# First layer's residual: eight DVE operations from PSUM instead of a DVE multiplication and a POOL addition

### What does this kernel compute?

```python
# layer 0, per image; xf is (4096, 64)
f, g, hh = xf @ wf + bf, xf @ wg + bg, xf @ wh + bh     # 8, 8, 64 channels
attn = softmax(einsum('bnk,bmk->bnm', g, f), axis=-1)
x = gamma * einsum('bnm,bmc->bnc', attn, hh) + x        # the sum that the change is about
# layer 1, per image
q, k, v = x @ Wq + bq, x @ Wk + bk, x @ Wv + bv         # 64 channels each
attn = softmax(einsum('bic,bjc->bij', q, k), axis=-1)
out = gamma * einsum('bmn,bmc->bnc', attn, v) + x
```

### What does the change do?

`attention0` no longer writes the divided values of a chunk to a buffer of its own. It waits for `x` and for the stored output of the image before, and then runs eight `scalar_tensor_tensor` operations of 128x64, one for each block of 64 channels: value from PSUM, times its reciprocal sum, plus `x`, straight to `x_mid`. The last of them signals `x_mid_ready`, for which TensorE now waits where it waited for `att0_ready`. POOL's `residual`, the buffer `att0` and its semaphore are gone.

```diff
-            for n, (free, by) in enumerate(((y_ready, FREE), (att0_ready, FREE), (x_mid_ready, FREE), (y_stored, 16 * FREE),
+            for n, (free, by) in enumerate(((y_ready, FREE), (x_mid_ready, FREE), (y_stored, 16 * FREE),
...
-            def residual(image, q):
-                pool.wait_ge(x_loaded, 16 * (2 * image + 3))
-                pool.wait_ge(y_stored, (image * NCH + FREE) * 16)
-                pool.wait_ge(att0_ready, image * NCH + q + 1 + FREE)
-                nc.gpsimd.tensor_tensor(x_mid[:, q * BPC:(q + 1) * BPC, :], att0[:, :, :],
-                                        x_in[:, (q + 1) * BPC:(q + 2) * BPC, :], ALU.add).then_inc(x_mid_ready, 1)
-
...
                             if on_pool(i):
                                 add_probs(two * 2 + par, q, i)
-                            if q > 0 and i == U0:
-                                residual(two * 2 + par, q - 1)
-                    residual(two * 2 + par, NCH - 1)
...
                     if q > 0 and i == TURN_AT + 1:
-                        pe.wait_ge(att0_ready, image * NCH + q + FREE)
+                        pe.wait_ge(x_mid_ready, image * NCH + q + FREE)
...
             def attention0(image, q, pair):
 
                 dve.wait_ge(turned0, image * NCH + q + 1)
-                dve.wait_ge(x_mid_ready, image * NCH + q + FREE)
                 sums = pair[:, 1, 0:SQ].rearrange("p (k c r) -> p c k r", k=SQ // P, c=SUMS)[:, :, :, 0]
                 values = pair[:, 0, :].rearrange("p (k a c) -> p a k c", a=2, c=C)
                 chain.link(nc.vector.reciprocal(inv_sum0[:, :].rearrange("p (c k) -> p c k", c=SUMS), sums))
-                nc.vector.tensor_tensor(att0[:, :, :].rearrange("p (a k) c -> p a k c", a=2), values,
-                                        inv_sum0[:, :].rearrange("p (a k) -> p a k", a=2).unsqueeze(3)
-                                        .to_broadcast([P, 2, BPC // 2, C]), ALU.mult).then_inc(att0_ready, 1)
+                dve.wait_ge(x_loaded, 16 * (2 * image + 3))
+                dve.wait_ge(y_stored, (image * NCH + FREE) * 16)
+                for b in range(BPC):
+                    k, a = b % (BPC // 2), b // (BPC // 2)
+                    place = (k * 2 + a) * C
+                    mm = nc.vector.scalar_tensor_tensor(x_mid[:, q * BPC + b, :], pair[:, 0, place:place + C],
+                                                        inv_sum0[:, b:b + 1], x_in[:, (q + 1) * BPC + b, :],
+                                                        ALU.mult, ALU.add)
+                mm.then_inc(x_mid_ready, 1)
```

More of the change, by code:

```diff
@@ L142, in attention_pair_kernel @@
         d_sb = sb("d_sb", [P, SQ], F32)
-        att0 = sb("att0", [P, BPC, C], F32)
         e_whole = sb("e_whole", [P, U1, CH], F32)
@@ L180, in attention_pair_kernel @@
         st_ready, exp0_done, pv0_done = sem("st_ready"), sem("exp0_done"), sem("pv0_done")
-        att0_ready, x_mid_ready = sem("att0_ready"), sem("x_mid_ready")
+        x_mid_ready = sem("x_mid_ready")
         x_abs_ready, bound_ps, w1s_ready = sem("x_abs_ready"), sem("bound_ps"), sem("w1s_ready")
```

### Where does the old version spend its time?

How to read it: one execution, slowest core, us unless ns; L and a number is a source line. 1 busy time by engine, 2 the same in 40 slices (tenths; PEclk the granted TensorE clock), 3 DMA queues, 4 the chain that set the end, 5 groups by cost and what they waited for, 6 DMA issues and landing times.

```text
span 4226.4 us, 84183 instructions
## 1 busy us (share of the span) xinstructions
PE 4030.3 (95%) x25681; PEld 1349.5 (32%) x25681; DVE 3271.2 (77%) x6298; ACT 3191.0 (76%) x5674; POOL 1953.5 (46%) x909
## 2 busy tenths in 40 slices
PE   4999999999999999999999999999999999999999
PEld 3223332233322333223332233323333233322333
DVE  3877887778877787777877788777887778877787
ACT  2466896778867788767986689776897678977788
POOL 3596106941089311992029910497105961079410
PEclk7799999999999999999999999999999999999999
DMA  1001000010000000000000000001000010000000
GB/s 33 1 1 31 1 1 11 1 31 1 1 12 11 21 1 11 1 11 21 1 12 1 18 14 1 11 1 31 1 1 12 1 31 1 1 11 3 30 1 11
DMA packets 15060, 41.88 MB, mean 10 GB/s; under 512 B 4068, under 2 KB 4068, under 8 KB 12260
## 3 DMA queue, kind: packets, MB, share of 16 engines
q1 hardware_dynamic: 14692, 36.96, 2.9%
HBM read 20.17 MB, written 8.39 MB: 7 GB/s over the span
## 4 chain that ended last, share of the span: by engine, by line
PE 84%; DVE 6%; issue 6%; ACT 3%; POOL 0%; SPq 0%; DVEq 0%; DMA 0%; ACTq 0%; POOLq 0%
PE sum_banks L480 23%; PE sum_banks L578 20%; PE score_banks L566 20%; PE score_banks L466 12%; PE sum_banks L502 3%; PE sum_banks L438 2%; DVE tile_max L922 1%; DVE o_tr L1089 1%; ACT e_whole L816 1%; PE score_banks L430 1%; DVE c_stack L949 1%; ACT g_tr L734 1%; PE sum_banks L415 1%; DVE k_low L969 0%; DVE x_mid L1140 0%
## 5 line engine op out<-in xcount | busy, mean ns | idle before, releaser
L816 ACT ACTIVATE e_whole<-score_banks,exp_bias,down 128x512 f32<-128x512 f32 x2048 | 1573.9, 773 | 249.8 <-DVE o_tr L1089 211.3
L922 DVE TENSOR_REDUCE tile_max<-sum_banks 128x1 f32<-128x512 f32 (+1 forms) x2128 | 1364.8, 685 | 444.0 <-PE sum_banks L438 440.5
L355 POOL TENSOR_TENSOR e_sum<-e_sum,e_whole 128x1024 f32<-128x1024 f32 x704 | 1659.5, 2357 | 83.0 <-ACT e_whole L752 31.9
L752 ACT ACTIVATE e_whole<-score_banks,no_bias,down 128x1024 f32<-128x1024 f32 x1024 | 1229.0, 1204 | 527.1 <-PE score_banks L466 516.1
L1089 DVE TENSOR_SCALAR_CACHE_REDUCE o_tr<-score_banks,neg_down 128x1024 f32<-128x1024 f32 x1024 | 1313.6, 1283 | 320.4 <-PE score_banks L566 281.4
L480 PE MATMUL sum_banks<-e_whole,proj 128*64 128x512 f32 x4096 | 1123.3, 626 | 0.0
L578 PE MATMUL sum_banks<-e_whole,v_scaled 128*64 128x512 f32 x4096 | 1066.7, 602 | 45.1 <-DVE v_scaled L1079 17.1
L566 PE MATMUL score_banks<-k_high,q_split 128*64 128x512 f16 x4096 | 810.2, 388 | 30.6 <-ACT e_whole L816 9.7
L566 PE MATMUL score_banks<-k_low,q_split 128*64 128x512 f16 x4096 | 799.2, 382 | 0.0
L438 PE MATMUL sum_banks<-f_tr,g_tr 33*128 33x512 f16 x2128 | 700.4, 402 | 19.0 <-DVE tile_max L922 14.6
L352 POOL TENSOR_TENSOR e_sum<-e_whole 128x1024 f32<-128x1024 f32 x32 | 75.4, 2357 | 1355.5 <-ACT e_whole L752 1355.5
(11 more groups left out here) (147 smaller groups left out, 1868.5 us busy)
## 6 DMA issues: line engine op xcount, KB each, us to landing
x_in<-in_x_dram SPq DMA_DIRECT2D x19, 1024.0 KB, 4.9
out_dram<-x_mid SPq DMA_DIRECT2D x32, 256.0 KB, 2.7
k_high<-k_high SPq DMA_DIRECT2D x32, 128.0 KB, 2.2
k_low<-k_low SPq DMA_DIRECT2D x32, 128.0 KB, 2.2
w<-in_L_conv_wg_dram SPq DMA_DIRECT2D x2, 2.0 KB
w<-in_L_conv_wf_dram SPq DMA_DIRECT2D x2, 2.0 KB
w<-in_L_conv_wh_dram SPq DMA_DIRECT2D x2, 16.0 KB
b<-in_L_conv_bh_dram SPq DMA_DIRECT2D x1, 32.0 KB
```

The costliest lines, as they stand in the source:

```text
L355: nc.gpsimd.tensor_tensor(acc, acc, e_whole[:, i % U0, :], ALU.add).then_inc(e_added, 1)
L752: nc.scalar.activation(e_whole[:, i % U0, :].rearrange("p (a n) -> p a n", a=2), score_banks[:, 2 * (i % 2):2 * (i % 2) + 2, :], ACT.Exp, ...
L816: nc.scalar.activation(e_whole[:, u, h * BANK:(h + 1) * BANK], score_banks[:, 2 * (u % 2) + h, :], ACT.Exp, bias=exp_bias[:, u:u + 1], sca ...
L922: nc.vector.reduce_max(tile_max[:, blk, j:j + 1], sum_banks[:, (2 + j % banks) % 4, :], AX_X).then_inc(a_used, 1)
```

### How fast was the old version?

| | |
|---|---|
| median of three runs | 4228.95 us |
| the profiled execution, its own time | 4228.57 us |
| its span in the trace | 4226.4 us |
| TensorE matmuls busy | 4030.3 us (95%) |
| DVE busy | 3271.2 us (77%) |
| ScalarE busy | 3191.0 us (76%) |
| POOL busy | 1953.5 us (46%) |
| the multiplication in `attention0` (L960) | 24 from `score_banks`, 691 ns each; 8 from `sum_banks`, 692 ns each |
| POOL's residual addition (L361) | 32, median 1284 ns |
| chain that ended last | TensorE 84%, DVE 6%, ScalarE 3%, POOL 0% |

### Did it help?

Change in run time: +1.2%.

The changed kernel takes 4276.5 us (median of 4 runs, 4256.43 to 4289.34); the kernel before, run beside it, 4225.3 us (4 runs, 4221.15 to 4231.31). The ratio is 1.0116 with a 95% interval of 1.0079 to 1.0153: the change costs about 51 us, by the interval 33 to 65 us, as the four runs of the changed kernel lie up to 33 us apart.

A forecast was written before the change was run, and what follows sets the result against it. The prediction took TensorE to bound the first layer, with DVE's time at each turn delaying it. It summed 4229 + 17 (24 chunk turns) + 9 (eight image ends) = 4255 us, range 4238 to 4276.

The forecast's parts named there:

- TensorE sets the pace in the first layer and can't catch up: First layer: TensorE is busy for 192.75 of 195 us between 182 and 377 us, with no idle time to catch up.
- A DVE operation of 64 columns takes 0.27 to 0.32 us: Turn of a chunk: eight such operations replace one 0.69 us multiplication, 0.18 to 0.24 us apart, 1.6 to 2.0 us together.
- Each of 24 turns costs 0.5 to 0.9 us, 17 us in all: First three chunks of each image: TensorE goes on 0.5 to 0.9 us later, past about 0.5 us of slack; about 17 us.
- The end of each image costs the extra DVE time, 9 us in all: Fourth chunk: second layer's first scores wait for k_low behind DVE's operations, 0.9 to 1.3 us later, eight times; about 9 us.
- their removal is worth nearly nothing: First layer: dropping POOL's 1.28 us residual additions gives back at most a sliver of TensorE's 2.25 us idle time.
- The sum, 4255 us: Whole kernel: 4229 us before, plus 17 us at chunk turns and 9 us at image ends.

### Why was the prediction right in direction and half the size?

The measured 51 us (4225.3 to 4276.5 us) have two causes of about the same size. About 25 us are the eight short DVE operations in place of one, on TensorE's path. About 26 us are a wait that the change made longer without touching it: the DVE operation that writes 8 float16 row maxima for each partition has to wait for the end of whichever POOL addition is running, 1.72 us in the mean after and 1.14 us before, since the removal of POOL's residual addition shifted the others. With this wait taken away in both kernels (the small operations on the row maxima written in a form that doesn't wait, and the low half left out) they took 4226.7 and 4201.3 us, 25.5 us apart. Taken matmul by matmul from the traces of before and after, TensorE lost 15.2 us at the 24 turns of a chunk (where it waits for DVE to read the turned values), 7.5 us at the ends of the images and 22.9 us behind that operation.

- TensorE sets the pace in the first layer and can't catch up. Right: it was busy for 192.75 of 195 us there in the kernel before, and the delays of the turns are still there at the next turn.
- A DVE operation of 64 columns takes 0.27 to 0.32 us, one follows the other every 0.18 to 0.24 us, eight take 1.6 to 2.0 us. Right, at the low end: 276 ns each, eight in 1.62 us, which is one every (1.62 - 0.276) / 7 = 0.192 us. The Trainium skill, "VectorE: DVE Perf Modes", section "The TRN2 errata", gives 120 cycles plus one for each column for a result from PSUM at 0.96 GHz, an estimate of (120 + 64) / 0.96 = 192 ns; the trace agrees for the step from one to the next, not for the 276 ns of one.
- Each of 24 turns costs 0.5 to 0.9 us, 17 us in all. Right in size: 0.53 to 0.74 us in the mean, 15.2 us. Its own figures give 0.4 to 0.8 us (1.6 to 2.0 us, less the 0.69 us of before and the 0.53 us of slack). In the first chunk of each image there is something that it didn't have: the first of the eight starts 0.45 to 0.48 us after the start of the reciprocal, in the other chunks 0.24 to 0.25 us, as in all chunks before. What holds it there was not tried.
- The end of each image costs the extra DVE time, 9 us in all, since `k_low` (the low half of the second layer's keys) stands behind it in DVE's order. Right: TensorE's wait for `k_low` went from 0.80 to 2.16 us in the first image, the wait for `x_mid` fell from 0.67 to 0.25 us, and each image lost 0.94 us there, 7.5 us in all.
- "their removal is worth nearly nothing", said of POOL's additions. This is the step that failed. It asked only what the freed time of POOL could give back, at most the 2.25 us that TensorE was idle, and not what POOL's other additions do to DVE once they come at another time. The removal cost 23 us: with POOL's addition gone and DVE's single multiplication kept (x not added), the kernel took 4249.2 us against 4226.1 us. With a useless POOL addition put back in the changed kernel, it took 4259.7 us instead of 4276.5, a difference that is at the edge of the noise; in the traces 18 us came back behind the operation on the row maxima.
- The sum, 4255 us, is 21.5 us short, and the measured median lies at the upper end of the range, half a microsecond above its 4276. The missing term is the wait of DVE for POOL: 22.9 us of the 53.3 us between the traces arose behind that operation. The other two terms, 17 + 9 = 26 us, are close to what the two kernels differ by once that wait is out, 25.5 us.

The row that gave it away stood in the trace before: an operation on 8 values with a mean of 1143 ns beside one of 195 ns on the same values. Here an operation that was too long for its size was waiting inside its own bar.

What stays open: some 8 us between the two traces are scattered, 6.6 us of them in the second layers. There they go with TensorE's clock, which was at the lower of its two levels (1.2 in place of 2.4 GHz) for 263 us after and 240 us before: in all eight images TensorE lost time where it had more of the lower clock than before, and gained where it had less, 4.6 us lost with 12.3 us more of it in the third image, 4.7 us gained with 10.2 us less in the fifth. Why the clock differed was not tried. Other DVE operations changed with POOL's phase as well: the one that writes `part_scr` in the second layer went from 50.3 to 60.2 us in all, those that write `fg_low` and `down` from 15.9 to 9.3 us. No run shows what these are worth. Nor was it tried by how much POOL's phase has to shift for the best or the worst wait.

### What carries over to other kernels?

Where one engine runs back-to-back work with few gaps, look for short operations of the other engines whose mean is many times that of their neighbours. They may be waiting for something shared; here what they paid depended on the phase of POOL's additions, so that removing work cost time. Before splitting an operation into n pieces, count the fixed part n times and compare with the slack: here 0.69 us became 1.62 us, with 0.5 us of slack. Where the path runs through one engine's order, the pieces delay all that stands behind them in that order too.

### What did the runs show of the hardware?

- A DVE `tensor_scalar` of 128x8 from SBUF to SBUF took 185 ns with POOL idle. With a POOL addition running it ended 39 to 47 ns after the addition's end, 64 times of 64 in the two traces, up to 1.87 us after its own start. The profile shows this as the operation's own time, and names nothing that it waited for.
- The same 8 values in the form with an accumulator took 186 to 194 ns, plus 104 ns for reading the accumulator, 33 times of 33, beside the same POOL work.
- A DVE `scalar_tensor_tensor` on 8 values with both inputs in SBUF took up to 2.39 us against 195 ns, in the 6 of 33 cases of the kernel with the useless POOL addition in which a POOL addition had started 24 ns or more before it; it ended 49 to 52 ns after that addition. In the 7 cases of this kernel and of before and after in which POOL's addition had started 1 to 3 ns before it, it took 193 to 197 ns.
- Taking this wait out of the kernel before made it 25 us faster (4226.07 to 4201.26 us); that run left the low half of the row maxima out, so it is a measure of the wait and not a finished kernel.
